# A two-layer graph attention kernel: one edge code for both layers, kept in memory between them

**Profile.** The page is one execution under the profiler, slowest core; times in us unless marked ns, Lnnn a source line. Parts: engine busy times, 40 slices in busy tenths (PEclk is TensorE's granted clock), DMA queues, the critical chain, the costliest instruction groups (busy, mean ns, idle before and its releaser), DMA issues.

```text
span 600.3 us, 16397 instructions
## 1 busy us (share of the span) xinstructions
PE 546.1 (91%) x6474; PEld 490.9 (82%) x6474; DVE 541.8 (90%) x928; ACT 474.8 (79%) x639; POOL 22.2 (4%) x20
## 2 busy tenths in 40 slices
PE   5979999999999999999638699999999999999994
PEld 5648888888888888888527689989888988989994
DVE  3699999999898989898899999999899989999892
ACT  0669994959595959553397889999999999999960
POOL 1200001010101010010000000000000000000000
PEclk9988999999999999999757889999999999999998
DMA  8976398989798989898208878886779588881000
GB/s 269 312 253 204 109 343 273 308 276 319 265 318 271 317 279 314 277 310 322 74 2 294 310 276 282 284 312 221 273 260 337 173 308 291 277 316 44 3 20 20
DMA packets 64204, 145.84 MB, mean 243 GB/s; under 512 B 5592, under 2 KB 13464, under 8 KB 64152
## 3 DMA queue, kind: packets, MB, share of 16 engines
q1 hardware_dynamic: 59416, 142.72, 68.8%
q10 hardware_dynamic: 4736, 2.36, 1.5%
HBM read 142.94 MB, written 2.13 MB: 242 GB/s over the span
## 4 chain that ended last, share of the span: by engine, by line
PE 65%; issue 13%; DVE 11%; ACT 9%; DMA 1%; DVEq 0%; SPq 0%; ACTq 0%
PE banks L426 37%; PE banks L397 23%; ACT sign L260 9%; DVE mask L377 3%; PE banks L1418 2%; DVE featT L346 1%; PE banks L1423 1%; DMA featT<-in_inlayer2T 1%; DVE edge L306 1%; PE banks L775 1%; DVE vals L1319 1%; PE banks L392 1%; DVE x L517 0%; DVE acc L745 0%; DVE xy L753 0%
## 5 line engine op out<-in xcount | busy, mean ns | idle before, releaser
L397 PE MATMUL banks<-xy,mask 128*128 128x130 f16 x4096 | 257.5, 223 | 14.8 <-DVE mask L377 7.5
L397 PEld LDWEIGHTS banks<-xy,mask 128*128 128x128 fp8e4 x4096 | 242.9, 98 | 22.4 <-issue 17.6
L260 ACT ACTIVATE sign<-edge,nfc 128x1024 int8<-128x1024 f32 x243 | 254.7, 1136 | 0.0
L426 PE MATMUL banks<-xy,mask 128*128 128x258 f16 x2048 | 232.6, 275 | 4.5 <-DVE mask L324 4.3
L426 PEld LDWEIGHTS banks<-xy,mask 128*128 128x128 fp8e4 x2048 | 200.3, 98 | 35.8 <-issue 5.0
L236 ACT ACTIVATE sign<-f1bc,nfc 128x512 int8 (+1 forms) x256 | 160.6, 719 | 0.2 <-issue 0.2
L306 DVE TENSOR_SCALAR edge<-raw 128x2048 int8<-128x2048 int32 x64 | 77.9, 1220 | 0.1
L455 ACT ACTIVATE tb<-banks,uvcur 128x258 f32<-128x258 f32 x32 | 15.2, 474 | 57.7 <-PE banks L426 57.7
L316 DVE TENSOR_TENSOR mask<-edge,sign 128x512 int32<-128x512 int32 x64 | 43.5, 679 | 1.9 <-ACT sign L236 0.8
L373 DVE TENSOR_TENSOR mask<-f1bc,sign 128x1024 int32<-128x1024 int32 x32 | 39.1, 1221 | 6.7 <-ACT sign L260 5.9
L324 DVE TENSOR_TENSOR mask<-edge,mask 128x512 int32<-128x512 int32 x64 | 43.7, 683 | 0.1
(11 more groups left out here) (140 smaller groups left out, 312.9 us busy)
## 6 DMA issues: line engine op xcount, KB each, us to landing
raw<-in_adjT SPq DMA_DIRECT2D x128, 1024.0 KB, 5.3
edge<-f_rows SPq DMA_DIRECT2D x8, 512.0 KB, 6.8
x<-in_x ACTq DMA_DIRECT2D x4, 512.0 KB, 12.3
featT<-in_inlayer2T SPq DMA_DIRECT2D x4, 512.0 KB, 7.9
result<-x SPq DMA_DIRECT2D x3, 512.0 KB, 3.8
result<-x SPq DMA_DIRECT2D x2, 256.0 KB, 2.6
mask<-in_W ACTq DMA_DIRECT2D x2, 64.0 KB, 6.8
mask<-in_W SPq DMA_DIRECT2D x1, 64.0 KB, 1.9
```

The costliest lines, as they stand in the source:

```text
L260: last = nc.scalar.activation(sign1(g)[:, j * WB:(j + 1) * WB], f1row[:, hh, :], ACT.Sign, bias=nfc[:, G * g + j, 2 + hh:3 + hh], scale=-1.0)
L397: mm = nc.tensor.matmul(bank[k][:, 130 * kind:130 * kind + 130], mask1(g, kind)[:, c], v[:, G * g + j, hh, kind, :, :], start=False, stop= ...
L426: mm = nc.tensor.matmul(sums(L, k, 0)[kind], mask_of(L, g, kind, 0)[:, c], v[:, t, 0, kind, :, :], start=begin, stop=end)
```

**Starting point.**

| | before |
|---|---|
| time, median of 3 | 600.62 us (600.41 to 601.68) |
| the profiled execution's own time, its span | 602.11 us, 600.3 us |
| TensorE busy | 546.1 us (91%) |
| VectorE busy | 541.8 us (90%) |
| ScalarE busy | 474.8 us (79%) |
| loads of the adjacency | 128 of 1 MB |
| DMA, whole span | 145.84 MB, mean 243 GB/s |
| edge tests, layer 1 and layer 2 | 64 and 64, about 1.22 us each |
| sign tiles of layer 2, ScalarE and VectorE | 243 and 13 |

**Computes.**

```python
def layer1(h, adj):                                # h = relu(layernorm(x))
    f = inlayer2 @ W.T + b
    logits = (f @ w1 + b1)[:, None] + (f @ w2 + b2)[None, :]
    bias = -1e9 * (1.0 - (adj > 0))
    return softmax(leaky_relu(logits, 0.01) + bias, axis=-1) @ h

def layer2(h, adj):                                # two heads of 64
    s1, s2, v = ...                                # projections of h
    e = leaky_relu(s1[:, None, :] + s2[None, :, :], 0.2)
    e = where(adj[:, :, None] == 1, e, -9e15)
    return einsum('ijh,jhc->ihc', softmax(e, axis=1), v)

x = x + layer1(relu(layernorm(x)), adj)
x = x + layer2(relu(layernorm(x)), adj)
```

**Patch.** The edge test of layer 1 writes `min(adj, 2) * 96` as an unsigned byte: 0 for no edge, 0x60 for 1, 0xC0 for more. Bit 0x40 is `> 0` for the masks of layer 1, bit 0x20 joined with the sign is `== 1` for those of layer 2; each mask operation now picks its bit with one more `and`. 40 of the 64 code tiles (all of blocks 0 and 1, the even groups of the others) are stored to memory by the sync engine's queue during layer 1, between its loads; an edge test waits until the store of the tile before it in the ring has ended. Layer 2 loads pairs of them; for the odd groups of its blocks 1 to 3 it still loads and tests the adjacency (24 tests). Three or four sign tiles of each pass 0 to 6 more than before are written by VectorE. Layer 2's loops are written out on the sync engine, ScalarE and VectorE.

```diff
-VECTOR_SIGNS = (6,)
-LAST_SIGNS = (1, 2, 3, 4, 5, 6, 7)
+FRESH = (1, 3, 5, 7)
+EDGES_AT = ((2, 3, 5, 6), (0, 2, 3, 5))
+SIGNS_OF = {0: (1, 3, 5, 7), 1: (1, 2, 5, 7), 2: (2, 3, 5, 7), 3: (1, 2, 5, 7), 4: (2, 3, 5, 7), 5: (1, 2, 5, 7), 6: (2, 3, 5, 7), 7: (1, 2, 3, 4, 5, 6, 7)}
-ONE8 = 56.0
+ONE8 = 32.0
+CODE = 96.0
+BIT = (0x40404040, 0x20202020)
...
+        def store_edges(sp, b, g):
+
+            sp.dma_start(codes[bass.ds(b * NG + g, 1), :, :].rearrange("o p i -> p (o i)"),
+                         edge[:, g % RING, :]).then_inc(stored[g % RING], 16)
+
+        def load_edges(sp, b, g):
+
+            if edge_count(b, g) > 1:
+                sp.wait_ge(edge_in[g % RAW], 16 * edge_count(b, g) - 16)
+            sp.dma_start(edges1(g).rearrange("p (f i) -> p f i", f=2),
+                         codes.rearrange("(b g) p i -> p b g i", g=NG)[:, 2 * b:2 * b + 2, g, :]).then_inc(edge_in[g % RAW], 16)
+
+        def kept(b, g):
+
+            return b == 0 or g not in FRESH
...
+            if held is not None:
+
+                dve.wait_ge(stored[g % RING], held)
+            nc.vector.tensor_scalar(edge[:, g % RING, :].bitcast(U8), raw[:, g % RAW, :], 2.0, CODE,
+                                    ALU.min, ALU.mult).then_inc(L["edge_done"], 1)
...
-                last = nc.vector.tensor_tensor(words(mask_of(L, g, 0, hh)), words(edge[:, g % RING, :]),
-                                               words(sign_of(L, g, hh)), ALU.bitwise_and)
+                last = nc.vector.scalar_tensor_tensor(out=words(mask_of(L, g, 0, hh)), in0=words(edge[:, g % RING, :]), scalar=BIT[0],
+                                                      in1=words(sign_of(L, g, hh)), op0=ALU.bitwise_and, op1=ALU.bitwise_and)
...
+            nc.vector.scalar_tensor_tensor(out=words(mask1(g, 0)), in0=words(edges1(g)), scalar=BIT[1], in1=words(sign1(g)),
+                                           op0=ALU.bitwise_and, op1=ALU.bitwise_and).then_inc(L1["pos_done"], 1)
...
             def loads0():
                 for g in range(RAW, NG):
                     load_unit(sp, L0, 0, g, False)
-                with sp.Fori(1, NB) as b:
+                    store_edges(sp, 0, g - RAW)
+                for b in (1, 2):
                     for g in range(NG):
                         load_unit(sp, L0, b, g, False)
+                        if g < RAW:
+                            store_edges(sp, b - 1, g + RAW)
+                        elif b == 1 or kept(b // 2, g - RAW):
+                            store_edges(sp, b, g - RAW)
+                with sp.Fori(3, NB) as b:
+                    for g in range(NG):
+                        load_unit(sp, L0, b, g, False)
+                        if kept(1, g):
+                            store_edges(sp, b - 1 if g < RAW else b, (g - RAW) % NG)
...
             def first1():
...
-                    def edges_of_next():
-                        if 0 < g < NG - 1:
-                            vector_edge1(dve, 0, 2 * g + 2, True)
-                            vector_edge1(dve, 0, 2 * g + 3, True)
...
+                    def signs_of_next():
+                        if g + 1 in SIGNS_OF[0]:
+                            vector_sign1(0, g + 1)
...
-            def edges_ahead():
-                for s in range(RAW):
-                    vector_edge1(dve, 0, s, True)
```

More of the change, by code:

```diff
@@ L11 @@
 F8 = mybir.dt.float8e4
+U8 = mybir.dt.uint8
 ACT = mybir.ActivationFunctionType
@@ L219, in load_unit, with edge_count, fresh_index, load_wide @@
                          adjT_t[:, G * g:G * g + G, bass.ds(b * IB, IB)]).then_inc(L["adj_in"][g % RAW], 16)
[L221 to L226, removed]
+        def store_edges(sp, b, g):
[8 more added lines that the diff above has]
+            return b == 0 or g not in FRESH
+        def edge_count(b, g):
+            return sum(kept(c, f) for c in range(b + 1) for f in range(NG) if f % RAW == g % RAW and (c < b or f <= g))
+        def fresh_index(b, m):
+            return 2 * len(FRESH) * (b - 1) + m
+        def load_wide(sp, b, m):
+            n, s = fresh_index(b, m), 2 * FRESH[m // 2] + m % 2
+            if n >= RAW:
+                sp.wait_ge(L1["edge_done"], n - RAW + 1)
+            sp.dma_start(raw[:, n % RAW, :].rearrange("p (t i) -> p t i", t=2),
+                         adjT_t[:, 2 * s:2 * s + 2, b * WB:(b + 1) * WB]).then_inc(L1["adj_in"][n % RAW], 16)
         def scalar_signs(act, b, g, first, begin, end):
@@ L250, in scalar_unit, with pieces, taken_by, scalar_signs1 @@
                 scalar_signs(act, b, g, first, 0, G)
-        def scalar_signs1(act, p, hh, g, first, taken, begin, end):
-            if begin == 0 and (not first or g >= RING):
+        def pieces(tile, b, g):
+            return tile.rearrange("p (f j i) -> p j f i", f=2, j=G) if kept(b, g) else tile.rearrange("p (j f i) -> p j f i", f=2, j=G)
+        def taken_by(p):
+            return sum(len(SIGNS_OF[q]) for q in range(p))
+        def scalar_signs1(act, p, hh, g, begin, end):
+            if begin == 0 and NG * p + g >= RING:
                 act.wait_ge(L1["pos_done"], NG * p + g - RING + 1)
-                act.sem_inc(L1["act_begun"], 1)
-            count = G - 1 if g in taken else G
+            count = G - 1 if g in SIGNS_OF[p] else G
             for j in range(begin, min(end, count)):
-                last = nc.scalar.activation(sign1(g)[:, j * WB:(j + 1) * WB], f1row[:, hh, :], ACT.Sign,
-                                            bias=nfc[:, G * g + j, 2 + hh:3 + hh], scale=-1.0)
+                last = nc.scalar.activation(pieces(sign1(g), p // 2, g)[:, j], f1row[:, hh, :].rearrange("p (f i) -> p f i", f=2),
+                                            ACT.Sign, bias=nfc[:, G * g + j, 2 + hh:3 + hh], scale=-1.0)
                 if j == count - 1:
                     last.then_inc(L1["s_ready"], 1)
-        def scalar_unit1(act, p, hh, g, taken, first=False):
-            if g == SUMS_AT[1] and not first:
+        def scalar_unit1(act, p, hh, g):
+            if g == SUMS_AT[1] and p > 0:
                 lead = SIGN_LEAD[1]
-                scalar_signs1(act, p, hh, g, first, taken, 0, lead)
+                scalar_signs1(act, p, hh, g, 0, lead)
                 scalar_low1(act, p - 1, 0)
-                scalar_signs1(act, p, hh, g, first, taken, lead, lead + 1)
+                scalar_signs1(act, p, hh, g, lead, lead + 1)
                 scalar_low1(act, p - 1, 1)
-                scalar_signs1(act, p, hh, g, first, taken, lead + 1, G)
+                scalar_signs1(act, p, hh, g, lead + 1, G)
             else:
-                scalar_signs1(act, p, hh, g, first, taken, 0, G)
+                scalar_signs1(act, p, hh, g, 0, G)
         def sign1(g):
@@ L323, in vector_neg, with vector_unit, vector_edge1 @@
             for hh in range(L["H"]):
-                last = nc.vector.tensor_tensor(words(mask_of(L, g, 1, hh)), words(edge[:, g % RING, :]),
-                                               words(mask_of(L, g, 0, hh)), ALU.bitwise_xor)
+                last = nc.vector.scalar_tensor_tensor(out=words(mask_of(L, g, 1, hh)), in0=words(edge[:, g % RING, :]), scalar=BIT[0],
+                                                      in1=words(mask_of(L, g, 0, hh)), op0=ALU.bitwise_and, op1=ALU.bitwise_xor)
             last.then_inc(L["mask_ready"], 1)
-        def vector_unit(dve, L, b, g, first, within=lambda: None):
+        def vector_unit(dve, L, b, g, first, within=lambda: None, held=lambda g: None):
             if g == 0:
-                vector_edge(dve, L, b, g, first)
+                vector_edge(dve, L, b, g, first, held(g))
             vector_pos(dve, L, b, g, first)
             if g < NG - 1:
-                vector_edge(dve, L, b, g + 1, first)
+                vector_edge(dve, L, b, g + 1, first, held(g + 1))
             within()
             vector_neg(dve, L, b, g)
[L339 to L347, removed]
+        def vector_edge1(dve, b, m):
+            n, g = fresh_index(b, m), FRESH[m // 2]
+            dve.wait_ge(L1["adj_in"][n % RAW], 16 * (n // RAW + 1))
+            dve.wait_ge(L1["mask_ready"], 2 * NG * b - NG + g + 1)
+            nc.vector.tensor_scalar(edges1(g)[:, (m % 2) * 2 * WB:(m % 2 + 1) * 2 * WB].bitcast(U8), raw[:, n % RAW, :], 2.0, CODE,
+                                    ALU.min, ALU.mult).then_inc(L1["edge_done"], 1)
         def mask_free1(dve, p, g, first):
@@ L358, in mask_free1, with vector_sign1, vector_unit1 @@
                 dve.wait_ge(L1["mask_used"], (NG - 1) * p + g - RING + 2)
-        def vector_sign1(hh, g):
-            nc.vector.tensor_scalar(sign1(g)[:, (G - 1) * WB:], f1row[:, hh, :],
+        def vector_sign1(p, g):
+            hh = p % 2
+            nc.vector.tensor_scalar(pieces(sign1(g), p // 2, g)[:, G - 1], f1row[:, hh, :].rearrange("p (f i) -> p f i", f=2),
                                     nfc[:, G * g + G - 1, 2 + hh:3 + hh], ONE8, ALU.is_ge, ALU.mult).then_inc(L1["t_ready"], 1)
```

(132 more changed lines are left out.)

80 lines of the change are left out of this document (40 added, 40 removed).

**Predicted.** The prediction took ScalarE and VectorE together to pace layer 2's steady passes, VectorE pass 0 and TensorE layer 1. It summed 600.6 - 15 - 8 - 1 + 4 = 581 us, range 572 to 592.

**Outcome.** Change in run time: -3.2%.

| | before | after |
|---|---|---|
| time, median of 4 | 601.06 us (600.41 to 601.68) | 581.30 us (580.63 to 582.01) |
| span of the profiled execution | 600.3 us | 578.9 us |
| VectorE busy | 541.8 us | 509.5 us |
| ScalarE busy | 474.8 us | 451.6 us |
| DMA, whole span | 145.84 MB | 124.90 MB |

The changed kernel takes 0.9675 of the time of before, with a 95% interval of 0.9663 to 0.9687: 19.8 us less.

A forecast was written before the change was run, and what follows sets the result against it.

The forecast's parts named there:

- Passes 1 to 6, forecast 15 us: Layer 2, 48 units: moving signs to VectorE and dropping edge tests balances ScalarE and VectorE, gaining 15 us.
- balanced like this I expect 3.9 us per unit: Layer 2's steady passes: 3.9 us per unit of 64 matmuls against about 4.2 before.
- Pass 0, forecast 8 us: Layer 2's first pass, bound by VectorE: without edge tests ScalarE takes over, 1.4 us less over six units, 8 us.
- Layer 1, forecast 4 us lost: Layer 1, at TensorE's pace: the added stores find no DMA room in block 1, costing 4 us.
- 294 GB/s becomes 331, share 0.98: Layer 1's DMA traffic with the stores added: share rises from 0.87; block 0 has room, block 1 has not.
- The case in which stores saturate the DMA engines, near 610 us: Layer 1 edge tests wait, 4 us per block; layer 2 stays at 4.1 us per unit. Any slowdown: chance 0.08.
- The four tests at the end of layer 1, forecast 1 us: End of layer 1: four edge tests go, about 1 us of them on the path.
- The longer mask operation, forecast free: VectorE's masks: the added bit operation costs nothing, from 688 ns for 516 elements against 679 ns for 512.

**Why the total was right, though its terms were not.**

The main cause of the measured gain: in passes 1 to 6 of layer 2 ScalarE set the pace (busy 200.2 us of 203.0), and VectorE was so close behind (193.4 us) that it could not take signs from it. The stored codes took 24 edge tests off VectorE there, and this made the room for 18 signs of ScalarE's; the six passes became 9.5 us shorter and came within 4 us of TensorE's own pace. Pass 0 was VectorE's own, and without its edge tests it became 10.3 us shorter. The two parts of the change, alone and together, on the whole kernel:

| | tests as before | tests mostly replaced by loads |
|---|---|---|
| signs as before | 600.7 us | 592.6 us |
| more signs on VectorE | 605.7 us | 581.3 us |

(The first row and the lower left are of one comparison; the changed kernel had its own, against 601.1 us.) Passes 1 to 6 alone, us:

| kernel | passes 1 to 6 | ScalarE busy | VectorE busy |
|---|---|---|---|
| before | 203.0 | 200.2 | 193.4 |
| 24 of the tests replaced by loads, signs as before | 203.0 | 200.5 | 169.4 |
| all tests, more signs on VectorE | 206.9 | 180.9 | 201.6 |
| both: the changed kernel | 193.6 | 181.4 | 177.3 |
| the changed kernel without any test | 189.8 | 181.4 | 152.9 |

Taking tests from VectorE alone gains nothing, because ScalarE keeps the pace. Moving the signs alone loses 3.9 us, because VectorE then has it (some 1.4 us of this go with a lower granted clock, 0.89, in pass 6 of that execution). Both together gain 9.5.

Point by point:

- **Passes 1 to 6, forecast 15 us, measured 9.5.** The forecast had ScalarE and VectorE together setting the pace, from VectorE's 29.4 us of 30 in one stretch. That stretch was a full one: the stretches of 30 us beside it had 27.6, and over all six passes VectorE was busy 28.6 of 30. ScalarE alone set the pace; that VectorE had to lose tests before it could take signs held. The two engines' new loads came out as forecast: ScalarE 3.8 us per unit (181.4 / 48 = 3.78), VectorE 3.75 (177.3 / 48 = 3.69). The size failed in the step "balanced like this I expect 3.9 us per unit": measured were 193.6 / 48 = 4.03. TensorE's pace was taken from 128 matmuls in 7.53 us inside a pass, 3.8 us per unit. That leaves out the opening of a pass: eight one-row matmuls, each with the eight matmuls behind it 0.72 us (seven such from 539.74 to 544.81 in the changed kernel's last pass), where eight matmuls alone take 8 x 58 ns = 0.46 us (456 in 26.45 us). This is 2 us per pass. With all tests gone the passes took 31.6 us, 3.95 per unit, so the other engines had no more than 203.0 - 189.8 = 13.2 us to give back. The last pass of before, at TensorE's pace and 31.7 us long, would have told this. The other 3.7 us (193.6 - 189.8, before rounding) went when the last 24 tests did: in pass 2 of the changed kernel a test stands with results and a sign ahead of a mask for which TensorE waits 0.72 us, and passes 4 and 6 are as long. TensorE's waits for such masks add up to 2.2 us; the rest of the 3.7 was not followed up.
- **Pass 0, forecast 8 us, measured 10.3.** Right in cause: VectorE had been busy 30.00 us of 30 there, and with only the tests replaced by loads, the signs shared out as before, it fell from 47.7 to 38.9 us. ScalarE was then busy throughout, with its four signs and one further operation 5.1 to 5.2 us per unit; the forecast had this as 5.3. But the changed kernel also gives four signs of pass 0 to VectorE, which the forecast left out. Its units are 4.69 us apart, and 5.24 where VectorE writes a sign; VectorE had no gap in either, and ScalarE waited 0.60 us for it. This sharing is worth the other 1.5 us.
- **Layer 1, forecast 4 us lost, measured nothing.** This step was wrong. "294 GB/s becomes 331, share 0.98 ... block 1 has not [room]" took the DMA share (the mean busy share of the core's 16 DMA engines) for a limit at 1.0, so 331 / 0.98 = 338 GB/s for all there is. Layer 1 took 236.4 us with the stores and 236.5 without. It ran at 383 GB/s in block 1, and with every store made twice at 405 GB/s, share 1.05, with the kernel at 580.7 us. The case in which stores saturate the DMA engines, near 610 us, did not arise for the same reason. (The Trainium skill, page "Perfetto Trace Analysis", section "Identifying the Most-Contended Engine", calls the occupancy of the 16 DMA engines misleading; the share of 1.05 without loss of time agrees.)
- **The four tests at the end of layer 1, forecast 1 us, measured nothing.** VectorE ran them from 271.64 to 276.27 us, while TensorE worked at its last tiles until 279.37: from layer 1's last masked matmul to pass 0 there were 30.8 us before and 30.9 after.
- **The longer mask operation, forecast free: it is**, 678 ns against 679.
- **Fewer bytes in layer 2** was no part of the sum. The profile of before shows no engine waiting for a transfer in passes 1 to 6, and in the changed kernel with the signs shared out as before 30 us of these passes moved 155 GB/s in place of 286 while the passes kept their length.

The errors had opposite signs: 5.5 us too much gain in passes 1 to 6, 4 us of loss that did not come, 2.3 us too little in pass 0, 1 us too much at the end of layer 1. That the forecast of 581 us met the measured 581.3 is in part luck: these errors cancelled.

**What to carry to other kernels.**

Where one engine sets the pace and a second is close behind, price both together. Relief for the second alone may be worth nothing (24 tests less: 203.0 us as before), and work moved onto it may cost time (206.9 us); trying one part of this change alone would have called either useless in these passes. Read which engine sets the pace from its busy time over whole periods, not from one stretch. Take the floor that the third engine sets from a whole period in which it never waited (here the last pass, 31.7 us), not from its best run of instructions. A high DMA share is no proof of a limit; ask whether an engine waits for transfers and how much slack the rings of buffers leave.

**What the runs showed of the hardware.**

- The mean DMA share can pass 1 with time left: loads and stores together moved 405 GB/s over 30 us at a share of 1.05, and what grew was the median time of a 1 MB load from issue to landing, 5.3 us before the change and 7.9 here, behind rings of four.
- A scalar_tensor_tensor with two bit operations on int32 takes as long as a tensor_tensor with one: 678 and 679 ns for 512 words, 1219 and 1221 for 1024.
- A one-row matmul among full ones has a price: it adds 0.26 us to the 0.46 us of the eight matmuls behind it.
- The granted clock in 320 to 350 us was 0.86 before and 1.00 after: in pass 0 TensorE had paused 2.5 us ahead of one unit and 3.0 ahead of another, and ran the 64 matmuls of each in 5.45 us, where another unit of that pass took 3.85, so part of them at the lower of its two levels (1.2 GHz); now 328 matmuls follow each other in 19.85 us. VectorE was busy 30.00 us of 30 there before, so those units waited for masks anyhow, and none of the gain is put down to the clock.
